# A four-layer graph network on Trainium2: the third layer's dense product with its features held once, blocks of targets on two halves of TensorE's columns

### What is the reference?

```python
def _L2_gnn_ref(feat, weight1, weight2, src, dst):
    out_deg = clip(segment_sum(ones_e, src, N), 1.0)
    feat_n = feat * rsqrt(out_deg)[:, None]
    h_src = feat_n[src]
    copy_sum = segment_sum(h_src, dst, N)
    inner_sum = segment_sum(h_src * feat_n[dst], dst, N)
    rst = copy_sum @ weight1 + inner_sum @ weight2
    in_deg = clip(segment_sum(ones_e, dst, N), 1.0)
    return rst * rsqrt(in_deg)[:, None]
...
h = maximum(layernorm(x), 0.0)
x = x + _L2_gnn_ref(h, weight1, weight2, src, dst)
```

### What does the change do?

The features are held once, 64 columns wide. For each source block two products are made where one was: the even target blocks of the quad go to PSUM's partitions 0 to 63, the odd ones to 64 to 127, each with 64 stationary columns and half of the moving ones. The feature transposes take two blocks at a time and fill both halves. The sums and their products with the targets' features now lie in two tiles (`sumT`, `hdT`) with even blocks on the upper half of the partitions, odd ones on the lower, so the combine is two accumulating products of 64 rows each, and writes even and odd blocks to separate banks. The weights are loaded to both halves.

```diff
+            for i in range(2):
+                for n, weights in enumerate((w2a, w2b)):
+                    sp.dma_start(w2_sb[i * D:(i + 1) * D, n, :], weights).then_inc(s_weights3, 16)
...
-                for g in range(QUADS):
+                for g in range(-(-SW // 4)):
...
-                    nc.scalar.activation(hsT[D:P, cols], bank(g % 2)[D:P, 0:cols.stop - cols.start], ACT.Copy).then_inc(s_hsT, 1)
+                    nc.scalar.activation(hdT[0:rows, g * BANK:g * BANK + n], bank(g % 2)[0:rows, 0:n], ACT.Copy).then_inc(s_hsT, 1)
...
                 for j in range(n_win):
-                    last = nc.tensor.matmul(acc[:, g % 4 * BANK:g % 4 * BANK + many * P], twin(i * SW + j), block_in[i][:, 0:many, j * P:(j + 1) * P],
-                                            start=(i == 0 and j == 0), stop=(i == 1 and j == n_win - 1))
+                    for odd in range(min(2, many)):
+                        n_cols = (many + 1 - odd) // 2 * P
+                        last = nc.tensor.matmul(acc[odd * D:(odd + 1) * D, g % 4 * BANK:g % 4 * BANK + n_cols], hd[:, i * SW + j, :], block_in[i][:, odd:many:2, j * P:(j + 1) * P],
+                                                start=(i == 0 and j == 0), stop=(i == 1 and j == n_win - 1))
...
-                    turn_pe(pe, s_hsTp, s_hsT, P, twin)
+                    for p in range(SW):
+                        n_rows = min(2, NW - 2 * p) * D
...
+                        last = nc.tensor.transpose(bank(p // 4 % 2)[0:n_rows, p % 4 * P:(p % 4 + 1) * P], hd[:, 2 * p:min(2 * p + 2, NW), :].rearrange("p w d -> p (w d)"), ident[:, :])
...
             for w in range(NW):
                 if w % 4 == 0:
-                    pe.wait_ge(s_catT, w // 4 + 1)
+                    pe.wait_ge(s_catT, w // 4 + 1 if w // 8 % 2 == 0 else QUADS)
...
-                last = nc.tensor.matmul(bank(2 + w // 8 % 2)[:, (w % 8) * D:(w % 8 + 1) * D], kvT[:, w * P:(w + 1) * P], w2_sb[:, :], start=True, stop=True)
+                rows, cols = slice(w % 2 * D, (w % 2 + 1) * D), slice(w // 2 * P, (w // 2 + 1) * P)
+                for n in range(2):
+                    last = nc.tensor.matmul(combined(w)[:, w % 8 // 2 * D:(w % 8 // 2 + 1) * D], (sumT, hdT)[n][rows, cols], w2_sb[rows, n, :], start=(n == 0), stop=(n == 1))
...
-            for i in range(2):
-                after(nc.vector.tensor_tensor(pair[:, :, i * D:(i + 1) * D], hs[:, :, :], hist[:, 0, :].unsqueeze(2).broadcast_to([P, NW, D]), ALU.mult))
+            after(nc.vector.tensor_tensor(hd, hs[:, :, :], hist[:, 0, :].unsqueeze(2).broadcast_to([P, NW, D]), ALU.mult))
...
-                nc.vector.tensor_copy(kvT[0:D, cols], acc[0:D, g % 4 * BANK:g % 4 * BANK + n])
-                nc.vector.tensor_tensor(kvT[D:P, cols], acc[D:P, g % 4 * BANK:g % 4 * BANK + n], hsT[D:P, cols], ALU.mult).then_inc(s_catT, 1)
+                nc.vector.tensor_copy(sumT[rows, cols], sums)
+                nc.vector.tensor_tensor(hdT[rows, cols], sums, hdT[rows, cols], ALU.mult).then_inc(s_catT, 1)
...
-                after(nc.vector.tensor_tensor(cs[:, ws, :], bank(2 + g % 2)[:, 0:n * D].rearrange("p (w d) -> p w d", d=D),
-                                              hist[:, 1, ws].unsqueeze(2).broadcast_to([P, n, D]), ALU.mult))
+                for odd in range(min(2, n)):
+                    few = slice(8 * g + odd, 8 * g + n, 2)
+                    m = (n + 1 - odd) // 2
+                    after(nc.vector.tensor_tensor(cs[:, few, :], combined(8 * g + odd)[:, 0:m * D].rearrange("p (w d) -> p w d", d=D),
+                                                  hist[:, 1, few].unsqueeze(2).broadcast_to([P, m, D]), ALU.mult))
```

More of the change, by code:

```diff
@@ L231, in gnn_kernel @@
         loop_sb = sb("loop_sb", [P, D])
-        w2_sb = sb("w2_sb", [P, D])
+        w2_sb = sb("w2_sb", [P, 2, D])
         wkv_sb = sb("wkv_sb", [P, 2, P])
@@ L440, in late_weights @@
             sp.dma_start(w1_sb[0:D, :, :], w1.rearrange("r i o -> i r o")).then_inc(s_weights3, 16)
-            sp.dma_start(w2_sb[0:D, :], w2a).then_inc(s_weights3, 16)
-            sp.dma_start(w2_sb[D:P, :], w2b).then_inc(s_weights3, 16)
+            for i in range(2):
+                for n, weights in enumerate((w2a, w2b)):
+                    sp.dma_start(w2_sb[i * D:(i + 1) * D, n, :], weights).then_inc(s_weights3, 16)
             for i in range(2):
@@ L536, in roots_act @@
                     act.wait_ge(s_kept[i], 2 * 16 * ((NW + 1 - i) // 2))
-                for g in range(QUADS):
-                    cols = slice(g * BANK, min(g * BANK + BANK, NP))
+                for g in range(-(-SW // 4)):
+                    n = min(4, SW - 4 * g) * P
+                    rows = P if 8 * g + 8 <= NW else D
                     act.wait_ge(s_hsTp, g + 1)
-                    nc.scalar.activation(hsT[D:P, cols], bank(g % 2)[D:P, 0:cols.stop - cols.start], ACT.Copy).then_inc(s_hsT, 1)
+                    nc.scalar.activation(hdT[0:rows, g * BANK:g * BANK + n], bank(g % 2)[0:rows, 0:n], ACT.Copy).then_inc(s_hsT, 1)
                 for b in range(T // G // 4):
@@ L589, in node_pe @@
             if k == 1:
-                pe.wait_ge(s_weights3, 16 * (W3 + 3))
+                pe.wait_ge(s_weights3, 16 * (W3 + 5))
                 pe.wait_ge(s_last_row, 2)
@@ L645, in stop_acc @@
             last.then_inc(lay.done, 1)
-        pair = recs[:, :, :].rearrange("p t r -> p (t r)")[:, 0:NW * P].bitcast(F32).rearrange("p (w c) -> p w c", c=P)
-        def twin(w):
-            return pair[:, w, :]
+        flat_recs = recs[:, :, :].rearrange("p t r -> p (t r)").bitcast(F32)
+        hd = flat_recs[:, 0:NW * D].rearrange("p (w d) -> p w d", d=D)
+        hdT = flat_recs[:, NW * D:NW * D + SW * P]
+        sumT = kvT[:, 0:SW * P]
         def dense_pe(pe):
@@ L663, in dense_pe @@
                 for j in range(n_win):
-                    last = nc.tensor.matmul(acc[:, g % 4 * BANK:g % 4 * BANK + many * P], twin(i * SW + j), block_in[i][:, 0:many, j * P:(j + 1) * P],
-                                            start=(i == 0 and j == 0), stop=(i == 1 and j == n_win - 1))
+                    for odd in range(min(2, many)):
+                        n_cols = (many + 1 - odd) // 2 * P
+                        last = nc.tensor.matmul(acc[odd * D:(odd + 1) * D, g % 4 * BANK:g % 4 * BANK + n_cols], hd[:, i * SW + j, :], block_in[i][:, odd:many:2, j * P:(j + 1) * P],
+                                                start=(i == 0 and j == 0), stop=(i == 1 and j == n_win - 1))
                 last.then_inc(s_block_used, 1)
                 if n == 1:
-                    turn_pe(pe, s_hsTp, s_hsT, P, twin)
+                    for p in range(SW):
+                        n_rows = min(2, NW - 2 * p) * D
+                        if p % 4 == 0 and p >= 8:
+                            pe.wait_ge(s_hsT, p // 4 - 1)
+                        last = nc.tensor.transpose(bank(p // 4 % 2)[0:n_rows, p % 4 * P:(p % 4 + 1) * P], hd[:, 2 * p:min(2 * p + 2, NW), :].rearrange("p w d -> p (w d)"), ident[:, :])
+                        if p % 4 == 3 or p == SW - 1:
+                            last.then_inc(s_hsTp, 1)
                 if n == 2:
@@ L687, in marks_pe @@
                 last.then_inc(s_fourp, 1)
-            pe.wait_ge(s_hsT, QUADS)
+            pe.wait_ge(s_hsT, -(-SW // 4))
             pe.wait_ge(s_fourT, T // G // 4)
@@ L747, in combine_pe, with combined @@
                 if w % 4 == 0:
-                    pe.wait_ge(s_catT, w // 4 + 1)
+                    pe.wait_ge(s_catT, w // 4 + 1 if w // 8 % 2 == 0 else QUADS)
                 if w % 8 == 0 and w >= 16:
                     pe.wait_ge(s_added, w // 8 - 1)
-                last = nc.tensor.matmul(bank(2 + w // 8 % 2)[:, (w % 8) * D:(w % 8 + 1) * D], kvT[:, w * P:(w + 1) * P], w2_sb[:, :], start=True, stop=True)
+                rows, cols = slice(w % 2 * D, (w % 2 + 1) * D), slice(w // 2 * P, (w // 2 + 1) * P)
+                for n in range(2):
+                    last = nc.tensor.matmul(combined(w)[:, w % 8 // 2 * D:(w % 8 // 2 + 1) * D], (sumT, hdT)[n][rows, cols], w2_sb[rows, n, :], start=(n == 0), stop=(n == 1))
                 if w % 8 == 7 or w == NW - 1:
                     last.then_inc(s_comb, 1)
+        def combined(w):
+            return bank((1 - w // 8 % 2) * 2 + w % 2)
         def norm_dve(dve, steps, k):
@@ L898, in sums2_dve @@
                     rows_dve(dve, steps)
-                cols = slice(g * BANK, min(g * BANK + BANK, NP))
-                n = cols.stop - cols.start
+                many = min(4, NW - 4 * g)
+                cols = slice(g * 2 * P, g * 2 * P + (many + 1) // 2 * P)
+                rows = slice(0, P if many > 1 else D)
+                sums = acc[rows, g % 4 * BANK:g % 4 * BANK + cols.stop - cols.start]
                 dve.wait_ge(s_block_used, 2 * (g + 1))
                 if g == 0:
-                    dve.wait_ge(s_hsT, QUADS)
-                nc.vector.tensor_copy(kvT[0:D, cols], acc[0:D, g % 4 * BANK:g % 4 * BANK + n])
```

(4 more changed lines are left out.)

### What did one profiled run look like?

One profiled execution on the slowest core, in us unless ns is written; L12 is line 12 of the kernel. 1 busy time (PEld: TensorE's weight loads), 2 busy tenths in 40 slices (PEclk: granted clock), 3 DMA queues, 4 the chain that ended last, 5 costly groups with the idle time before them and its releaser, 6 DMA issues.

```text
span 3933.9 us, 91440 instructions
## 1 busy us (share of the span) xinstructions
PE 3131.6 (80%) x31308; PEld 2820.4 (72%) x31309; DVE 2377.9 (60%) x4418; ACT 518.5 (13%) x1848; POOL 2539.5 (65%) x2530
## 2 busy tenths in 40 slices
PE   4888888888887778888888776878888888888883
PEld 2788888878884778777878775345777777777772
DVE  7777777777774677767777774234444444444434
ACT  2111122112112111111211111001000000000000
POOL 1777777777771777777777772004777777777741
PEclk8898988988898888988888887887555555555555
DMA  4222232111124111111111116524222222222220
GB/s 122 46 46 45 46 54 49 43 42 51 43 42 146 42 41 41 41 40 44 45 40 41 41 41 182 202 98 171 75 77 71 76 77 71 75 77 71 75 37 22
DMA packets 246952, 264.16 MB, mean 67 GB/s; under 512 B 175552, under 2 KB 176448, under 8 KB 246640
## 3 DMA queue, kind: packets, MB, share of 16 engines
q0 software_dynamic: 80688, 112.24, 13.8%
q1 hardware_dynamic: 154182, 109.13, 9.0%
q10 hardware_dynamic: 12026, 42.13, 2.8%
HBM read 185.50 MB, written 77.77 MB: 67 GB/s over the span
## 4 chain that ended last, share of the span: by engine, by line
POOL 49%; issue 22%; PE 10%; SPq 10%; DVE 5%; DMA 2%; ACT 1%; POOLq 0%; DVEq 0%; ACTq 0%
POOL kvT L560 29%; POOL scratch L1242 20%; SPq L427 8%; PE acc L664 3%; SPq L423 1%; PE work L1008 1%; PE work L600 1%; PE work L1020 1%; PE acc L637 1%; PE work L628 1%; DMA kvT<-table,stage_row 1%; DMA scratch<-counts 1%; DVE scratch L858 0%; DVE scratch L1517 0%; DVE scratch L1033 0%
## 5 line engine op out<-in xcount | busy, mean ns | idle before, releaser
L560 POOL DMA_INDIRECT kvT<-table,stage_row x1664 | 1681.7, 1011 | 617.3 <-issue 527.9
L628 PE MATMUL work<-scratch 128*128 128x128 bf16 x20800 | 1349.5, 231 | 253.0 <-ACT work L514 159.4
L628 PEld LDWEIGHTS work<-scratch 128*128 128x128 bf16 x20800 | 1310.1, 104 | 290.9 <-issue 289.8
L1242 POOL DMA_INDIRECT scratch<-table,stage_row x832 | 831.3, 999 | 576.1 <-DMA table<-evac 308.2
L858 DVE TENSOR_SCALAR scratch<-iotas,stage_f 128x1664 bf16<-128x1664 f16 x1664 | 1038.7, 684 | 228.8 <-PE work L628 211.5
L637 PE MATMUL acc<-kvT,scratch 128*128 128x65 f32 x3328 | 503.3, 322 | 154.9 <-DVE kvT L865 132.8
L637 PEld LDWEIGHTS acc<-kvT,scratch 128*128 128x128 f32 x3328 | 487.6, 237 | 172.5 <-issue 172.5
L1195 PE MATMUL acc<-kvT,scratch 128*128 128x68 f32 x1664 | 368.7, 423 | 70.7 <-issue 70.7
L1195 PEld LDWEIGHTS acc<-kvT,scratch 128*128 128x128 f32 x1664 | 358.9, 332 | 80.0 <-issue 80.0
L1164 PE MATMUL work<-q_parts,scratch 128*128 x2496 | 323.6, 232 | 75.8 <-issue 72.2
L1164 PEld LDWEIGHTS work<-q_parts,scratch 128*128 128x128 bf16 x2496 | 259.7, 104 | 148.8 <-issue 92.0
(11 more groups left out here) (246 smaller groups left out, 1434.3 us busy)
## 6 DMA issues: line engine op xcount, KB each, us to landing
kvT<-table,stage_row POOLq DMA_INDIRECT x1664
scratch<-locals_t SPq DMA_DIRECT2D x52, 512.0 KB
counts<-digits ACTq DMA_DIRECT2D x25, 832.0 KB
scratch<-counts SPq DMA_DIRECT2D x25, 832.0 KB, 7.8
counts<-digits ACTq DMA_DIRECT2D x25, 768.0 KB
scratch<-counts SPq DMA_DIRECT2D x25, 768.0 KB, 7.1
recs<-records SPq DMA_DIRECT2D x832, 2.0 KB
table<-evac SPq DMA_DIRECT2D x26, 512.0 KB, 2.6
```

The source lines that it names most:

```text
L560: pool.indirect_dma_start(ring[:, h, j, 0:D], None, table, bass.IndirectOffsetOnAxis(stage_row[h][:, j:j + 1], 0)).then_inc(lay.gathered[h ...
L628: last = nc.tensor.matmul(bank(s // 4)[:, s % 4 * P:(s % 4 + 1) * P], wide[(h * G + j) % WIDE][:, s * P:(s + 1) * P], hotb[h][:, j, :], st ...
L1242: pool.indirect_dma_start(rows3[h][:, j, :], None, table3, bass.IndirectOffsetOnAxis(stage_row[h][:, j:j + 1], 0)).then_inc(lay.gathered[h ...
```

### How long did it take before?

| | before |
|---|---|
| median of 3 runs | 3935.39 us |
| profiled execution, its own time | 3935.72 us |
| its span | 3933.9 us |
| mean granted TensorE clock | 0.753 |
| TensorE matmul busy | 3131.6 us (80%) |
| VectorE busy | 2377.9 us (60%) |
| GpSimd busy | 2539.5 us (65%) |
| products of line 664, busy | 141.9 us in 350 matmul records |
| moved over HBM | 185.50 MB read, 77.77 MB written |

### Faster or slower?

The kernel now needs 0.86% less time.

The changed kernel takes 3901.01 us (median of 4 runs, 3894.96 to 3905.26) where the kernel before took 3934.16 us (median of 4): a ratio of 0.9914, with a 95% interval of 0.9897 to 0.9931, so 33 us, and between 27 and 41 us, are saved. The profiled execution took 3894.96 us, the fastest of the four; its span is 3893.1 us.

What follows compares the result with a forecast made beforehand. The serial dense stage counts fully; behind the marks, DMA loading was to replace products as its pace. Saving 15 to 17 us up to the marks and 17 to 20 behind, less 1 to 4 at the combine, gave 33 us: 3903 us, 3889 to 3938.

Steps and rivals of the forecast that it cites:

- A part takes about 6 us.: Dense-stage products: one part of a full quad, 11.32 us before, takes about 6 us if both array halves work side by side.
- The forecast's way to a slower kernel: Dense-stage products: halves run serially, 60 ns exposed weight load per extra instruction, giving 3952 us; slower by over 0.2%: chance 0.12.
- Up to the marks 15 to 17 us.: Dense stage before the marks: three parts end near 2449 instead of 2464.5, including transposes and feature write, saving 15 to 17 us.
- The foreseen wait in the third part: Dense stage before the marks: TensorE has to wait for a load in the third part; no separate size given.
- DMA now sets the pace: 10.7 us for a part.: Dense stage behind the marks: loading sets the pace, 12 us for the first part, then six at 10.7 us.
- The 290 GB/s behind the estimate: Dense-stage loads: transfer rate assumed for a part of 3.1 to 3.4 MB, giving about 11 us of loading.
- 5 us for the short ones, 2 us of product.: End of the dense stage: the two short parts' loads take 5 us, followed by 2 us of product.
- The forecast's terms (6, 12, six of 10.7, 5 and 2 us): Behind the marks: first product 6 us, then first load 12, six at 10.7, short ones 5, product 2; 112 us before.
- the 17 to 20 that went into the forecast: Dense stage behind the marks: saving of 17 to 20 us, from about 89 us after 6 us, against 112 us before.
- At risk if TensorE is granted less clock.: TensorE, waiting more, may be granted less clock, like the 0.67 around the marks, putting some of the 33 us at risk.
- The combine gives 1 to 4 us back.: Combine: 100 instructions where 50 took 5.9 us, plus more VectorE steps, cost 1 to 4 us of the gain.
- the forecast's sum: Whole kernel: savings up to and behind the marks, less the combine's cost, make 33 us less.

### Why was the prediction right, and where sizes were off?

The forecast was 3903 us, 32 us less than before; 3901.01 us were measured, a ratio of 0.9914 (0.9897 to 0.9931). The main cause of the gain is that TensorE's column halves work side by side. With both kinds of target blocks sent to the left half, all else on TensorE kept, the kernel took 3936.9 us, as long as the kernel before (ratio 1.0001), and 52 product instructions took 11.44 us instead of 5.83. With the odd blocks' products left out, 26 instructions took the same 5.83 us that 52 take in the changed kernel. The direction and the mechanism were foreseen; that the number came within 2 us is in part luck, since errors of up to 8 us in its terms cancelled, as told below.

**"A part takes about 6 us."** Right: 5.83 us at full clock for a part of 13 source blocks, where the kernel before needed 11.32 us. The Trainium skill, TensorEngine Tiling (Array Packing), Key Properties, says that different tiles can run weight loads and matmuls in parallel. The trace agrees, with 112 ns from one instruction to the next on alternating halves and 220 ns on a single one. The forecast's way to a slower kernel, halves one after the other and 60 ns of exposed weight load for each extra instruction, did not come: even with all products on one half, 26 extra instructions with their loads made a part only 0.12 us longer (11.44 against 11.32 us). No run shows the 60 ns.

**"Up to the marks 15 to 17 us."** It was 14.9 us, just under that: 13.1 from the first product to the marks (39.6 us became 26.5) and 1.9 from writing the features once. The transposes, 13 instead of 25, end 2.2 us after they start instead of 4.4 (2429.30 to 2431.52; 2449.02 to 2453.39 before). The foreseen wait in the third part came, 4.43 us.

**"DMA now sets the pace: 10.7 us for a part."** The mechanism was right for the full parts, and the term was mis-sized: from 2484.79 to 2540.49 six intervals from part to part took 55.7 us, 9.3 us each, where 64 had been forecast. The 290 GB/s behind the estimate were read from a stretch in which the DMA engines were busy for 0.76 of the time, since a load could start only when TensorE had freed a buffer. With TensorE faster they were busy for 0.91 of those 55.7 us, at 359 GB/s. With all products of the new layout sent to one half, and so slow again, they ran at 290 GB/s once more, at a share of 0.73 (2525.50 to 2558.70): the 290 GB/s were the products' rate.

**"5 us for the short ones, 2 us of product."** This end of the stage took 15.0 us and not 7. A step was missing: the last short part's load goes into the buffer that the last full part uses, so it cannot start before that part's products are done. These took 8.1 us, the load then 4.1 and the last products 2.8, while the DMA engines were busy for only 0.17 of 2540.50 to 2551.40.

**The stretch from the marks to the combine.** It took 88.2 us. The forecast's terms (6, 12, six of 10.7, 5 and 2 us) add up to 89, which is close only because the pace was put 8 us too slow and the end 8 us too short. From these 89 us, where there had been 112, a saving of 23 follows and not the 17 to 20 that went into the forecast; those fit only if the first product's 6 us are counted twice. The measured saving is 24 us. That loads hold the stretch was shown by loading half of the counts: the changed kernel then took 3870.6 us, 30 us less, while the same halving on the kernel before gave 3 us (3931.6 against 3935.0).

**"At risk if TensorE is granted less clock."** It came: the mean granted clock from the marks to the combine was 0.86, where it had been 0.97. Behind a wait of 4.75 us TensorE began at 0.50 (1.2 GHz) and was back at 1.00 (2.4 GHz) 3.4 us later. Behind waits of 4.4 to 4.8 us parts of 48 instructions took 6.9 and 8.1 us instead of 5.40, parts of 52 took 7.4 and 7.9 instead of 5.83. With half of the loads, where the clock was 0.99, the products of this stretch took 56.2 us instead of 66.4, and the waits 7.8 us instead of 18.7. What clock alone would give back is not known: where DMA holds the pace, a part that ends earlier may only wait longer. At the end of the stage it cost in full, since the last load waited for the part that took 8.1 us instead of 5.40.

**"The combine gives 1 to 4 us back."** It gave back 0.1 us: 8.3 us from its first instruction to the next normalisation before, 8.4 after. Its 100 instructions of 64 rows follow each other every 55 ns (four in 0.22 us), the 50 of 128 rows did every 115 ns (32 in 3.68 us). That rows, too, were worked on side by side fits this, but no run took it apart.

**The sum.** In the two profiles the stage from the write of the features to the next normalisation is 38.7 us shorter, where the forecast's sum was 33; the medians differ by 33 us. In the profiles the work ahead of the stage was 5.9 us shorter, without an edit that bears on it; this is within the scatter, as the stage began anywhere between 2412.55 and 2424.72 in the profiles of four kernels with the new layout. Layer four was 3.9 us longer (1329.3 against 1325.4 us). The three other runs with the new layout had 1326.9, 1327.8 and 1327.3 us there, the half-load run of the old layout 1324.7 us. Whether layer four really lost 2 to 4 us to the change is open; the interval of the ratio, 27 to 41 us, holds both figures.

### What carries over to other kernels?

A stationary operand written twice to fill TensorE's 128 columns can be held once and the moving operand dealt out to the two column halves: here a float32 product of 64 output rows then costs half. Before counting the whole half as won, compare the time to load a buffer with the new time to use it: here 142 us of products could have become 75, which they took with half of the loads, and 39 us came out of the stage, because with two buffers a full part came only every 9.3 us and was used up in 5.4 to 5.8 us at full clock. Follow the buffers to the last part, too: its load cannot start before the part two ahead of it is done. Read a transfer rate together with the DMA engines' busy share; at a share of 0.76 the 290 GB/s were a rate of the consumer, not of the engines.

### What did the hardware show that was not expected?

- A busy time of TensorE near the whole of a stretch does not show that the array is full: 26 instructions on one half and 52 on both fill the same 5.83 us at the same clock of 1.00.
- The weight loads of 64 columns cost next to nothing, on one half as on two. Instructions of 256 columns at 220 ns on one half, and two such instructions in 224 ns on both halves, are near half of the 435 ns of 512 columns. The profile puts 137 ns (median) on these loads, so they run beneath the products.
- After some waits inside the stage the granted clock was down to half, although the engine was fully busy again: 0.50 and 0.59 in the first two stretches of 1.7 us behind a wait of 4.75 us, 1.00 from the third on. With half of the loads, waits of 0.57 to 2.21 us were followed by parts at full pace (48 instructions in 5.40 us, 52 in 5.83 us). The length of the wait alone does not sort the cases: in the changed kernel a part behind a wait of 2.10 us had a mean clock of 0.78 and took 7.52 us, and one behind no wait, but behind 3.23 us of one-column transposes, also had 0.78 and took 6.87 us instead of 5.40.
